# A state-space scan with a third product tile, a fourth drive and state tile, and rows of C loaded behind those of B

### Which function is being tuned?

```python
def mamba(x, ...):                       # once for each image and chunk of channels
    xi, z = jnp.split(in_proj(x), 2, axis=-1)         # 128 channels each
    xc = silu(causal_conv(xi) + conv_b)
    dt, Bs, Cs = split(xc @ x_proj_w.T)               # Bs, Cs: 16 states
    dt = softplus(dt @ dt_proj_w.T + dt_proj_b)
    def step(h, inp):
        dt_t, B_t, C_t, x_t = inp
        dA = jnp.exp(dt_t[:, :, None] * A)
        h = dA * h + (dt_t * x_t)[:, :, None] * B_t[:, None, :]
        y = jnp.einsum('bds,bs->bd', h, C_t)
        return (h, y)
    ...
    y = (ys + xc * D_param) * silu(z)
    return out_proj(y)

x = x + mixer(layer_norm(x))             # mamba on 4 chunks, norm, projection
t = t + ffn_8bit(layer_norm(t))
x = x + channel_attention(layer_norm(x))
t = t + mixture_of_experts(layer_norm(t))   # 8 experts, 2 for each token
```

### Which lines change?

Rows of C are issued two steps behind the rows of B in the queue. The token store, the next image's load and the residual's load move to later steps of the phase, and the next image's first statistics on ScalarE from step 14 to step 18. From step 18 on (the third of the second chunk), a third tile joins the rotation of products, a fourth that of states, and a fourth that of drives; they lie in tiles that the first chunk has finished with (`SZ`, `DTX`, `DT` of chunk 0). The waits follow the new rotations.

```diff
+def rotation(n, few, more_at):
+
+    return [k % few if k < more_at else (few, *range(few))[(k - more_at) % (few + 1)] for k in range(n)]
+
+def use_before(tiles, k):
+    return max((j for j in range(k) if tiles[j] == tiles[k]), default=None)
+
+MORE_AT = NS + 2
+PRODUCT_IN = rotation(NI, 2, MORE_AT)
+STATE_IN = rotation(NI, STATE_SLOTS, MORE_AT)
+DRIVE_IN = rotation(pool_drives(NI), 3, pool_drives(MORE_AT))
...
-        DRIVE = (DBX[:, 0, :], DBX[:, 1, :], SQ[:, 0, :])
-        STATE = (H[:, 0, :], H[:, 1, :], STD)
+
+        DRIVE = (DBX[:, 0, :], DBX[:, 1, :], SQ[:, 0, :], DT[:, 0, :])
+        STATE = (H[:, 0, :], H[:, 1, :], STD, DTX[:, 0, :])
+        PRODUCT = (HC[:, 0, :], HC[:, 1, :], SZ[:, 0, :])
...
-            for i in range(NI):
-                load_b(0, i)
-                load_c(0, i)
+            for i in range(NI + 2):
+                if i < NI:
+                    load_b(0, i)
+                if i >= 2:
+                    load_c(0, i - 2)
...
-                for i in range(2, NI):
-                    if i >= 4:
+                for i in range(4, NI + 2):
+                    if i < NI:
                         load_b(b, i)
                     if i == TOKENS_AT:
                         store_tm(b - 1)
                     if i == NEXT_AT:
                         sp.wait_ge(stored, b * 32)
                         sp.sem_inc(tokens_there, 1)
-                    load_c(b, i)
+                    load_c(b, i - 2)
...
-                    if d >= len(DRIVE):
-                        pool.wait_ge(h_ready, b * NI + (pool_driven(d - len(DRIVE)) + 1))
+                    if use_before(DRIVE_IN, d) is not None:
+                        pool.wait_ge(h_ready, b * NI + (pool_driven(use_before(DRIVE_IN, d)) + 1))
+                    elif d >= pool_drives(MORE_AT):
+                        pool.wait_ge(h_ready, b * NI + NS)
...
-                    if i >= 2:
-                        pool.wait_ge(ysum_done, b * NI + (i - 1))
-                    nc.gpsimd.tensor_tensor(HC[:, i % 2, :], c_rep(q), STATE[i % STATE_SLOTS], ALU.mult).then_inc(pool_read, 1)
+                    j = use_before(PRODUCT_IN, i)
+                    if j is not None:
+                        pool.wait_ge(ysum_done, b * NI + (j + 1))
+                    elif i >= MORE_AT:
+                        pool.wait_ge(yf_ready, b * NC + 1)
+                    nc.gpsimd.tensor_tensor(PRODUCT[PRODUCT_IN[i]], c_rep(q), STATE[STATE_IN[i]], ALU.mult).then_inc(pool_read, 1)
...
-FIRST_AT = 14
-TOKENS_AT, NEXT_AT, X_AT, TOK_AT = 8, 10, 16, 2
+FIRST_AT = 18
+TOKENS_AT, NEXT_AT, X_AT, TOK_AT = 12, 15, 18, 2
```

More of the change, by code:

```diff
@@ L779, in sum_states @@
                     for h in range(NH):
-                        m = mm(psum[:, 6 + h, :], ident[:, :], HC[:, i % 2, h * HL:(h + 1) * HL], False,
+                        m = mm(psum[:, 6 + h, :], ident[:, :], PRODUCT[PRODUCT_IN[i]][:, h * HL:(h + 1) * HL], False,
                                i % NS == NS - 1, skip_group_check=True)
@@ L1205, in drive @@
                         pool.wait_ge(dtx_done, b * NC + c + 1)
-                    if d >= len(DRIVE):
-                        pool.wait_ge(h_ready, b * NI + (pool_driven(d - len(DRIVE)) + 1))
+                    if use_before(DRIVE_IN, d) is not None:
+                        pool.wait_ge(h_ready, b * NI + (pool_driven(use_before(DRIVE_IN, d)) + 1))
+                    elif d >= pool_drives(MORE_AT):
+                        pool.wait_ge(h_ready, b * NI + NS)
                     pool.wait_ge(b_loaded[k], b * (pool_drives(NI) // B_SLOTS * 16) + (d // B_SLOTS + 1) * 16)
-                    nc.gpsimd.tensor_tensor(DRIVE[d % len(DRIVE)], B_REP[k], DTX[:, c, :], ALU.mult).then_inc(drive_ready, 1)
+                    nc.gpsimd.tensor_tensor(DRIVE[DRIVE_IN[d]], B_REP[k], DTX[:, c, :], ALU.mult).then_inc(drive_ready, 1)
                 def read_out(i):
@@ L1513, in scan @@
                 def scan(i):
-                    if i >= STATE_SLOTS:
-                        j = i - STATE_SLOTS
+                    j = use_before(STATE_IN, i)
+                    if j is not None:
                         if on_pool(j):
@@ L1525, in scan @@
                         dve.wait_ge(drive_ready, b * pool_drives(NI) + pool_drives(i + 1))
-                        decay, drive = decays[i % 2], DRIVE[pool_drives(i) % len(DRIVE)]
-                    v.tensor_tensor_scan(STATE[i % STATE_SLOTS], decay, drive, 0.0, ALU.mult, ALU.add).then_inc(h_ready, 1)
+                        decay, drive = decays[i % 2], DRIVE[DRIVE_IN[pool_drives(i)]]
+                    v.tensor_tensor_scan(STATE[STATE_IN[i]], decay, drive, 0.0, ALU.mult, ALU.add).then_inc(h_ready, 1)
                 def read_out(i):
@@ L1533, in read_out @@
                     dve.wait_ge(crep_ready, b * dve_reads(NI) + dve_reads(i + 1))
-                    if i >= 2:
-                        dve.wait_ge(ysum_done, b * NI + (i - 1))
-                    v.tensor_tensor(halves(HC[:, i % 2, :]), crep, halves(STATE[i % STATE_SLOTS]),
+                    j = use_before(PRODUCT_IN, i)
+                    if j is not None:
+                        dve.wait_ge(ysum_done, b * NI + (j + 1))
+                    v.tensor_tensor(halves(PRODUCT[PRODUCT_IN[i]]), crep, halves(STATE[STATE_IN[i]]),
                                     ALU.mult).then_inc(dve_read, 1)
```

### What did one profiled run look like?

How to read it: one execution, slowest core, us unless ns; L and a number is a source line. 1 busy time by engine, 2 the same in 40 slices (tenths; PEclk the granted TensorE clock), 3 DMA queues, 4 the chain that set the end, 5 groups by cost and what they waited for, 6 DMA issues and landing times. The chain is left out here.

```text
span 1892.8 us, 22487 instructions
## 1 busy us (share of the span) xinstructions
PE 1585.9 (84%) x6457; PEld 1005.2 (53%) x6458; DVE 1194.8 (63%) x1380; ACT 946.7 (50%) x1758; POOL 1047.3 (55%) x562
## 2 busy tenths in 40 slices
PE   5588789987888887878897788866299999999997
PEld 2233335643334553333464333445188888888896
DVE  3489997478998668989848899864812222222221
ACT  7767655875665776765587565531022122122122
POOL 0488880358886057989126888600154554554543
PEclk9799999979999999999999999987599999999999
DMA  3365550146553045555015646481012222222222
GB/s 100 108 209 191 181 185 1 53 148 230 166 201 124 1 142 183 211 176 197 14 47 149 235 158 208 142 337 69 12 34 34 39 39 33 39 38 34 37 30 29
DMA packets 76664, 216.06 MB, mean 114 GB/s; under 512 B 12396, under 2 KB 31157, under 8 KB 73238
## 3 DMA queue, kind: packets, MB, share of 16 engines
q1 hardware_dynamic: 60662, 196.25, 30.2%
q0 software_dynamic: 15904, 18.66, 6.3%
HBM read 193.47 MB, written 19.82 MB: 113 GB/s over the span
## 5 line engine op out<-in xcount | busy, mean ns | idle before, releaser
L443 PE MATMUL psum<-HC_sb,ident_sb 128*128 128x512 f32 x1024 | 500.6, 616 | 88.4 <-POOL HC_sb L1217 52.9
L443 PE MATMUL psum<-experts_sb 64*128 64x512 f32 (+5 forms) x906 | 285.4, 545 | 81.1 <-DVE experts_sb L1564 25.6
L443 PEld LDWEIGHTS psum<-HC_sb,ident_sb 128*128 128x128 f32 x1024 | 186.4, 194 | 310.8 <-issue 142.0
L1108 ACT ACTIVATE psum<-experts_sb 128x1024 f32<-128x1024 f32 x192 | 212.7, 1112 | 225.9 <-DVE experts_sb L1527 113.4
L1527 DVE TENSOR_TENSOR_SCAN experts_sb<-psum,DBX_sb 128x1024 f32<-128x1024 f32 x128 | 290.1, 2281 | 54.6 <-POOL DBX_sb L1209 40.8
L1943 ACT ACTIVATE hgt_sb<-psum_moe,b_sb 128x256 f32<-128x256 f32 (+1 forms) x312 | 116.2, 455 | 380.6 <-PE psum_moe L1850 380.6
L2095 DVE TENSOR_TENSOR YS_sb<-psum_moe,b_sb 128x256 f32<-128x256 f32 x71 | 30.2, 425 | 356.8 <-PE psum_moe L1850 353.3
L1850 PE MATMUL psum_moe<-XGT_sb,w1s_sb 128*128 128x256 f32 (+1 forms) x1248 | 254.2, 362 | 0.0
L1850 PE MATMUL psum_moe<-experts_sb,hgt_sb 128*128 x1136 | 251.7, 379 | 0.7 <-DVE YS_sb L2095 0.7
L1827 POOL DMA_INDIRECT out<-YS_sb,scat_sb x71 | 127.7, 1798 | 207.5 <-DVE YS_sb L2099 191.9
L1850 PEld LDWEIGHTS psum_moe<-XGT_sb,w1s_sb 128*128 128x128 f32 x1248 | 219.1, 192 | 25.3
(11 more groups left out here) (292 smaller groups left out, 2014.7 us busy)
## 6 DMA issues: line engine op xcount, KB each, us to landing
DA_sb<-bc_rows SPq DMA_DIRECT2D x96, 512.0 KB, 5.1
X_XT_sb<-bc_rows SPq DMA_DIRECT2D x80, 512.0 KB, 4.1
experts_sb<-bc_rows SPq DMA_DIRECT2D x48, 512.0 KB, 5.4
SQ_sb<-bc_rows SPq DMA_DIRECT2D x48, 512.0 KB, 5.7
T_sb<-bc_rows SPq DMA_DIRECT2D x20, 512.0 KB, 4.2
experts_sb<-w1T SPq DMA_DIRECT2D x8, 1024.0 KB, 19.0
experts_sb<-w2T SPq DMA_DIRECT2D x8, 1024.0 KB, 21.0
X_sb<-x_tok SPq DMA_DIRECT2D x5, 1024.0 KB, 7.5
```

The costliest lines, as they stand in the source:

```text
L443: return nc.tensor.matmul(o, lhsT, rhs, start=start, stop=stop, **k)
L1108: nc.scalar.activation(DECAY_SB if is_turned(i) else decays[i % 2], DT[:, c, :], ACT.Exp, scale=a_neg[:, s:s + 1]).then_inc(da_ready, 1)
```

### How fast was the old version?

| what | value |
|---|---|
| time, median of 3 runs | 1896.58 us (1894.45 to 1899.98) |
| the profiled execution's own time | 1894.62 us |
| its span in the trace | 1892.8 us |
| VectorE (DVE) busy | 1194.8 us, 63% |
| GpSimd (POOL) busy | 1047.3 us, 55% |
| TensorE (PE) matmul busy | 1585.9 us, 84% |
| ScalarE (ACT) busy | 946.7 us, 50% |
| scans on VectorE, 256 in all | 290.1 + 145.8 + 145.4 us, about 2.28 us each |
| drives on GpSimd into `DBX` | 2357 ns each |
| read-outs on GpSimd | 2358 ns each |
| read-outs on VectorE | 1204 ns each |

### What was expected?

VectorE's in-order work was taken to set the four scan phases, so only its idle time could go: 4.5 us a phase in later chunks plus 1.5 us in the first, 4 x 6 = 24 us, giving 1873 us (1856 to 1892 us).

### What happened to the run time?

Faster: a run takes 2.5% less time than it did.

The changed kernel took 1847.15 us (1844.92 to 1850.07) against 1895.51 us of the kernel before on the same chips: a ratio of 0.9745, with a 95% interval of 0.9719 to 0.9770.

What follows compares the result with a forecast made beforehand.

Steps and rivals of the forecast that it cites:

- VectorE's idle time: Scan phases: all the change can win; before the scans 54.6 + 16.2 us in the whole kernel, 17.7 us a phase.
- rows of B held up in the queue behind waiting rows of C: SyncE's queue: B rows come late because it stands at loads of C, 213.8 us in two phases; GpSimd waits 4.6 + 3.1 us.
- the later chunks: From about the second chunk on: half of 8.7 us of VectorE's idle time goes, 4.5 us a phase.
- Moving the store, the next loads and the statistics later costs nothing that VectorE feels: Scan phases: the later places of these transfers and statistics were given no cost to VectorE.
- the term for the first chunk: First chunk of each phase: only the order of loads acts, waits at the phase's start remain; 1.5 us a phase.
- about 9 us a phase into the first chunk: First chunk: VectorE's idle time there, from 17.7 us a phase and the 8.7 us found from about the second chunk on.
- the queue's largest wait: SyncE's queue at the loads of C: 213.8 us in two phases waiting for a read-out of GpSimd, making B rows late.
- GpSimd's wait for a product tile: Later chunks: GpSimd waits 8.9 us for TensorE to free a product tile; the extra tiles let it run ahead.
- The way to a slower kernel: Before the second chunk: late store, its wait and 1 MB load cost VectorE 4 us in each of three phases; 1909 us.

### Why was the prediction wrong?

**The main cause.** Of the gain of 48.4 us most is idle time of VectorE before its scans: what a late drive of GpSimd ended fell from 54.4 to 10.6 us, with the busy time of both engines the same within 2.4 us, and the four scan phases became 41.6 us shorter. The drives had been late because the rows of B were (GpSimd waited 88.7 us for them over the phases, and 28.3 us after): they stood in SyncE's queue behind transfers that could not be issued yet. About half or more came from moving the token store, the next loads and the statistics to later steps: alone this gave 27.9 us (20.5 us of it in the phases), and put back with the rest of the change in place it cost 25.5 us (26.7 in the phases). Issuing rows of C two steps behind those of B gave 19.9 us alone (16.2 in the phases) and cost 17.1 us when undone (13.1). Taking out the extra tiles cost 4.6 us, 1.8 us of it in the phases.

**What held.** The prediction named VectorE's idle time as all that could be won, GpSimd's drives as what ends it, and rows of B held up in the queue behind waiting rows of C as the reason. For the later chunks it expected 4.5 us a phase; they gave 23.2 / 4 = 5.8 us. It gave the row order and the tiles that gain together, and there the order counts: without the tiles the kernel was 4.6 us slower, without the order 17.1 us. That the size came out near is in part luck: with the order and the tiles but the early places the later chunks gained only 11.0 / 4 = 2.8 us a phase, and the rest came with the later places, which the prediction had priced at nothing.

**The step that failed.** "Moving the store, the next loads and the statistics later costs nothing that VectorE feels" priced this part as a cost of zero, and did not ask what the early places cost. From it followed the term for the first chunk: only the order of loads acts there, 1.5 us a phase, 6 us in four, as the waits at the phase's start remain. The first chunk gave 18.4 us, all in the three phases that have a token store, and its waits were not at the phase's start: in the second phase VectorE waited 1.6 and 3.9 us for the drives of steps 10 and 11. The store at step 8 waits for tokens that ScalarE makes in steps 4 to 7; the queue stood 18.6 us at it in the second phase and issued no row. With the store alone put back to step 8 these three first chunks grew by 10.0 us and the kernel by 10.4 us. The four places together also reach the later chunks: with all of them put back the second chunk took 52.6 to 54.0 us in place of 49.4 to 49.5, and there the trace shows the queue standing 6 us at the residual's load. All four put back cost 25.5 us; how the 15 us beyond the store's 10 divide between the next image's load, the residual's load and the statistics was not separated.

**A sum that mixed two waits.** The prediction put about 9 us a phase into the first chunk by taking 8.7 us, which only drives of GpSimd ended, from 17.7 us, which anything ended. Drives ended 54.4 of the 70.8 us, 13.6 us a phase, so by this way about 5 us lay in the first chunk. The trace has 5.3 to 5.8 us there in each of the second to fourth phase, and the change left no wait for a drive there.

**What misled.** The prediction took the queue's largest wait, 213.8 us in two phases for read-outs of GpSimd, as the measure of the harm. Much of it was slack: after the change the queue still waits 156.1 us in two phases for the same read-outs, and VectorE waits only 2.1 us a phase for drives. The list of the queue's waits had the token store's too, 36.0 us in two phases, 18.6 at the longest. A wait in the queue does harm by what is behind it and how soon that is needed, not by its total.

**The third tile.** GpSimd's wait for a product tile, 8.9 us in 162 us of the second phase, was also taken as a cost. With the later places and the row order but without the extra tiles GpSimd waits 70.6 us for product tiles over the kernel, and VectorE waits for GpSimd only 1.4 us more than with them.

**The way to a slower kernel** that the prediction feared, with the store, its wait and the 1 MB load just before the second chunk making VectorE wait 4 us more in each of three phases, did not come: that chunk took 49.4 to 49.5 us in the three phases in place of 51.4 to 52.8, with no wait for a drive in it. By then the B rows of the following steps had gone out.

**What lies outside the phases.** 3.5 us between the first two phases and 4.0 us behind the last are in the difference of the two profiled spans. Both go along with TensorE's time there, and not with the parts of the change. Between the first two phases the kernel before took 103.9 us at a mean granted TensorE clock of 0.94 (1 is the upper of its two levels, 2.4 GHz), and the changed kernel and the six partial versions took 99.6 to 101.0 us at 0.97 to 1.00, whatever their parts. From the last phase's last scan to the end, four of the eight kernels took 676.1 to 677.1 us with 594 us of busy matmuls, and the other four 672.6 to 673.9 us with 587 to 589 us; kernels with and without each part stand in both groups. What made the clock differ stays open.

### What carries over to other kernels?

In a queue that issues in the order of its program, put a transfer that waits for something (a store of fresh results, a load into a tile still in use) behind the prefetches that the next steps need, and late enough that its wait is over when the queue gets there. Read the queue's own waits by what stands behind each in the timeline: in the kernel before, 18.6 us at one store made VectorE wait 5.5 us in that chunk, while in the changed kernel 156.1 us at rows of C in two phases leave VectorE only 2.1 us of waits for drives in each. The Trainium skill, in "Perfetto Trace Analysis", section "Optimization Strategy", says that the same gap repeating on the engine that should be saturated can mean too few buffers; here it hardly was that, since without the three more tiles the later places and the row order already gave 43.5 of the 48.4 us.

### What did the runs show of the hardware?

One transfer that waited at the head of the queue left the DMA engines nearly idle. From 400 to 416 us of the kernel before, when the queue stood at the token store (busy us of PE, PEld, DVE, ACT and POOL with their instructions, granted clock, DMA share, GB/s), and in the 16 us after them:

```profile
400.00:416.00 16.00, 14.11 (x41) 7.10 (x40) 13.23 (x9) 12.98 (x27) 14.40 (x7) 0.79 0.05 20
416.00:432.00 16.00, 11.34 (x31) 4.92 (x30) 12.04 (x7) 8.57 (x16) 5.52 (x4) 0.85 0.92 296
```

The engines moved 20 GB/s, then 296 GB/s at 92% busy; VectorE and GpSimd were busy in the first stretch (13.23 and 14.40 of 16 us) and paid in the second (12.04 and 5.52 us). The harm of the blocked queue showed up later than the block. The Trainium skill, "Perfetto Trace Analysis", section "DMA Optimizations", suggests separate issuing engines for inputs and outputs; that would take the store from in front of the rows, and no run here tried it.

Packing the phases tighter slowed neither engine: a scan took 2281 ns before and 2274 after, a drive of GpSimd 2357 ns both times. The Trainium skill, "SBUF — State Buffer", section "Who interferes with whom", says that a VectorE instruction with two SBUF inputs contends with a GpSimd instruction that reads SBUF, and that one with at most one SBUF input does not, outside the modes that use two ports. The scans shown here have one of their two inputs in PSUM, and the trace agrees in that no slowdown shows.
